# Gate products moved ahead of the phase barrier, and wide matmuls around them and between the first merging groups

**Profile.** The page is one execution under the profiler, slowest core; times in us unless marked ns, Lnnn a source line. Parts: engine busy times, 40 slices in busy tenths (PEclk is TensorE's granted clock), DMA queues, the critical chain, the costliest instruction groups (busy, mean ns, idle before and its releaser), DMA issues.

```text
span 720.7 us, 13138 instructions; the slowest of 8 cores (712.4 to 720.7 us)
## 1 busy us (share of the span) xinstructions
PE 676.7 (94%) x4750; PEld 618.1 (86%) x4750; DVE 506.5 (70%) x927; ACT 449.0 (62%) x1069; POOL 342.0 (47%) x263
## 2 busy tenths in 40 slices
PE   8978899999999899899999999999999999999980
PEld 4757778877877677899999999999999999999970
DVE  3794775366357456143788899888998889888767
ACT  3456551872476373134678787888878787887562
POOL 2432301402020201005677877878788787878315
PEclk9988999999999899857999999999999999999995
DMA  8900004000100350445846755576556865585103
GB/s 202 277 22 1 1 1 137 0 1 32 72 1 0 117 178 1 129 178 149 292 130 221 247 200 188 169 251 233 174 192 193 260 216 181 166 261 152 48 16 124
DMA packets 25218, 97.54 MB, mean 135 GB/s; under 512 B 3250, under 2 KB 3378, under 8 KB 21826
## 3 DMA queue, kind: packets, MB, share of 16 engines
q1 hardware_dynamic: 25122, 96.67, 42.3%
q10 hardware_dynamic: 32, 0.03, 0.0%
HBM read 89.98 MB, written 6.72 MB: 134 GB/s over the span
## 4 chain that ended last, share of the span: by engine, by line
PE 52%; DVE 2%; DMA 2%; issue 1%; ACT 1%; SPq 0%; DVEq 0%
PE ps L1164 24%; PE ps L1177 13%; PE ps L1198 13%; DMA base<-shared_W 2%; DVE out_stats L1510 1%; PE ps L1227 0%; DVE tv_pool L1520 0%; SPq L1075 0%; DVE tv L1527 0%; PE ps L1214 0%; ACT sums L1294 0%; PE ps L1196 0%; DVE products L1534 0%; ACT tv_pool L1282 0%; DVE tv L1534 0%
## 5 line engine op out<-in xcount | busy, mean ns | idle before, releaser
L1379 POOL TENSOR_TENSOR sums<-sums,products 128x512 f32<-128x512 f32 x210 | 273.5, 1329 | 110.9 <-ACT products L1323 97.8
L1164 PE MATMUL ps<-gates,tv 128*128 128x64 f32 x1536 | 192.2, 281 | 0.5 <-DVE ge L1413 0.3
L1164 PEld LDWEIGHTS ps<-gates,tv 128*128 128x128 f32 x1536 | 191.3, 201 | 1.2 <-issue 0.8
L1323 ACT ACTIVATE products<-tv_pool,pool_gates 128x256 f32<-128x256 f32 x420 | 187.6, 505 | 0.3 <-POOL sums L1379 0.3
L1253 ACT CAST w<-ps 128x512 fp32r<-128x512 f32 x98 | 57.4, 586 | 101.2 <-DVE ps L1440 98.9
L1198 PE MATMUL ps<-hid,w 128*128 128x274 f32 x768 | 112.7, 293 | 0.0
L1198 PEld LDWEIGHTS ps<-hid,w 128*128 128x128 f32 x768 | 102.2, 190 | 0.0
L1445 DVE TENSOR_TENSOR w<-ps,w 128x512 fp32r<-128x512 f32 x98 | 67.3, 687 | 24.0 <-ACT w L1253 23.2
L1463 DVE TENSOR_TENSOR acc<-ps,acc 128x546 f32<-128x546 f32 x120 | 83.4, 716 | 0.1
L327 POOL TENSOR_TENSOR h<-h,norm_bias 98x512 f32<-98x512 f32 (+1 forms) x12 | 15.0, 1280 | 136.9 <-DVE rows L783 136.9
L1440 DVE TENSOR_TENSOR ps<-ps,base 128x512 f32<-128x512 f32 x98 | 67.6, 689 | 16.5 <-PE ps L1164 16.2
(11 more groups left out here) (172 smaller groups left out, 941.7 us busy)
## 6 DMA issues: line engine op xcount, KB each, us to landing
tv<-tv_W SPq DMA_DIRECT2D x90, 512.0 KB, 6.9
tv_pool<-tv_W_pool SPq DMA_DIRECT2D x16, 1024.0 KB, 6.4
base<-shared_W SPq DMA_DIRECT2D x16, 512.0 KB, 6.2
x_scratch<-xT SPq DMA_DIRECT2D x2, 1096.0 KB, 6.3
x<-x_scratch SPq DMA_DIRECT2D x2, 1096.0 KB, 14.4
v<-w_qkv SPq DMA_DIRECT2D x2, 1024.0 KB, 19.0
tv<-tv_W SPq DMA_DIRECT2D x1, 2048.0 KB, 12.3
raw_patches<-x SPq DMA_DIRECT2D x3, 588.0 KB
```

The source lines that it names most:

```text
L1164: m = pe.matmul(in_bank(c, k)[:, :, n * STRIPE:(n + 1) * STRIPE], lhs, gates[:], start=True, stop=True)
L1323: nc.scalar.activation(products[:, n // 2 % PRODUCTS, k], tv_pool[tc % 2][:, e], ACT.Copy, scale=pool_gates[:, 2 * pair + k, e:e + 1]).the ...
L1379: nc.gpsimd.tensor_tensor(total, total, products[:, m % PRODUCTS], ALU.add).then_inc(pooled, 1)
```

**Timings so far.**

| | before |
|---|---|
| median of 3 runs | 738.12 us (721.1 to 769.2) |
| profiled execution | 722.45 us, span of its slowest core 720.7 us (cores: 712.4 to 720.7) |
| TensorE busy | 676.7 us, 94% of the span |
| VectorE, ScalarE, GpSimd busy | 70%, 62%, 47% |
| granted TensorE clock, mean of the span | 0.945 of full speed on the slowest core |
| chain that ended last, by engine | PE 52% |
| L1164 merging matmuls, 128x64 | x1536, busy 192.2 us |
| L1177 hidden units, 128x274 | x768, busy 115.0 us |
| L1198 outputs, 128x274 | x768, busy 112.7 us |

**Task.**

```python
g = (jnp.einsum('bsh,eh->bse', relu(x @ gfc1_w.T + gfc1_b), gfc2_w) + gfc2_b).mean(axis=1)   # (32, 8)
W1m = W1 + jnp.einsum('be,efd->bfd', g, tv_W1)      # (32, 2048, 512)
b1m = b1 + g @ tv_b1
W2m = W2 + jnp.einsum('be,edf->bdf', g, tv_W2)      # (32, 512, 2048)
b2m = b2 + g @ tv_b2
h = relu(jnp.einsum('bsd,bfd->bsf', x, W1m) + b1m[:, None, :])
out = jnp.einsum('bsf,bdf->bsd', h, W2m) + b2m[:, None, :]
res = x + out                                        # then layer normalisation
```

**Modification.** The gate products, the VectorE work that makes the gates from them, and the product that spreads them over all partitions stand at the end of the first phase, in front of the barrier. The memory of the four gate tensors is kept over both phases, and the waits of the second phase on the gates are gone. Of the eight wide products at the end of the first phase three are left, and seven others stand among the gate products (two after each of their two sums, one before the spreading product and two after it). In the second phase, four wide products stand ahead of the first merging group, and three after each of the first seven groups, where one stood after six of them.

```diff
@@ prepare_and_attend, tensor engine: moved here from feed_forward
+                def gate_products():
+
+                    for bank, w, r, rows in ((REP_BANK, gfc2_rep, row_rep, P), (GE_BANK, gfc2T, gate_row, E)):
...
+                        t = pe.matmul(ps[0:rows, bank, 0:B], lhs, n_tokens[:], start=False, stop=True)
+                        t.then_inc(mix_mm, 1)
+                        keep_warm(2)
+
+                def spread_gates():
+
+                    pe.wait_ge(gates_ready, 3)
+                    pe.matmul(ps[:, POOL_GATES_BANK, 0:B * E], ones[0:E, :], spread[:].rearrange("e b k -> e (b k)"),
+                              start=True, stop=True).then_inc(mix_mm, 1)
...
                 units(unit)
-                keep_warm(8)
+                keep_warm(3)
+                for p in range(2):
+                    pe.wait_ge(gate_done[p], DC * (TURNS + 1))
+                gate_products()
+                keep_warm(1)
+                spread_gates()
+                keep_warm(2)
@@ prepare_and_attend, vector engine: make_gates and copy_pool_gates moved here unchanged
                 units(unit)
+                make_gates()
+                copy_pool_gates()
@@ feed_forward, tensor engine
+                WARMING, WARM_MERGES = 4, 3
...
                     if c == 0 and k == 0:
                         pe.wait_ge(first_ld, 16 * 4)
-                        pe.wait_ge(gates_ready, 2)
...
-                    if c == 0 and k == POOL_GATES_BANK:
-
-                        pe.wait_ge(gates_ready, 4)
...
-                gate_products()
-
-
+                for _ in range(WARMING):
+                    pe.matmul(ps[:, units(0) - 1, :], ident_r[:], tok_sample, start=True, stop=True)
                 for k in range(units(0)):
                     merge(0, k)
-                    if k == 0:
-                        spread_gates()
-                    elif k < units(0) - 1:
-
-                        pe.matmul(ps[:, units(0) - 1, :], ident_r[:], tok_sample, start=True, stop=True)
+
+                    if k < units(0) - 1:
+                        for _ in range(WARM_MERGES):
+                            pe.matmul(ps[:, units(0) - 1, :], ident_r[:], tok_sample, start=True, stop=True)
                 hidden_units(0, 0)
@@ feed_forward, scalar and vector engines: the waits on gates_ready are dropped
```

More of the change, by code:

```diff
@@ L197, in prepare_and_attend @@
         stats_done = sem("stats_done")
+        mix_mm, gates_ready = sem("mix_mm"), sem("gates_ready")
         def tok_banks(i, p):
@@ L212, in prepare_and_attend @@
         WARM_BANK, EARLY = 0, 7
+        REP_BANK, GE_BANK, POOL_GATES_BANK = 7, 6, 5
         PV_BANKS = [2, 3, 4]
@@ L543, in keep_warm @@
                                   start=True, stop=True)
+                def gate_products():
+                    for bank, w, r, rows in ((REP_BANK, gfc2_rep, row_rep, P), (GE_BANK, gfc2T, gate_row, E)):
+                        flat = "p a b -> p (a b)"
+                        for m in range(DC):
+                            lhs = w[:, m].rearrange(flat) if w is gfc2_rep else w[:, m]
+                            pe.matmul(ps[0:rows, bank, 0:B], lhs, gate_sums_all[:, :, m], start=(m == 0), stop=False)
+                        lhs = r[:].rearrange(flat) if r is row_rep else r[:]
+                        t = pe.matmul(ps[0:rows, bank, 0:B], lhs, n_tokens[:], start=False, stop=True)
[5 more added lines that the diff above has]
+                              start=True, stop=True).then_inc(mix_mm, 1)
                 def unit(i, p, j, has_next, has_second):
@@ L919, in _, with make_gates, copy_pool_gates @@
                 dve.wait_ge(init, 2)
+                def make_gates():
+                    dve.wait_ge(mix_mm, 1)
+                    dve.tensor_tensor(gates[:], stripe_mask[:].unsqueeze(1).to_broadcast([P, B, STRIPE]),
+                                      ps[:, REP_BANK, 0:B].unsqueeze(2).to_broadcast([P, B, STRIPE]),
+                                      ALU.mult).then_inc(gates_ready, 1)
+                    dve.wait_ge(mix_mm, 2)
+                    dve.tensor_scalar(ge[:], ps[0:E, GE_BANK, 0:B], 1.0 / S, None, ALU.mult).then_inc(gates_ready, 1)
+                    dve.wait_ge(gates_ready, 2)
+                    dve.tensor_tensor(spread[:], ge[:].unsqueeze(2).to_broadcast([E, B, E]),
+                                      ident[0:E, 0:E].unsqueeze(1).to_broadcast([E, B, E]), ALU.mult).then_inc(gates_ready, 1)
+                def copy_pool_gates():
+                    dve.wait_ge(mix_mm, 3)
+                    dve.tensor_copy(pool_gates[:], ps[:, POOL_GATES_BANK, 0:B * E]
+                                    .rearrange("p (b e) -> p b e", e=E)).then_inc(gates_ready, 1)
                 def unit(i, p, j, has_next, has_second):
@@ L963, in feed_forward @@
         w2 = [sb(f"w2_{k}", [P, 2, B, D], F32R) for k in range(2)]
[L964 to L967, removed]
         tv_biases, own_biases = sb("tv_biases", [P, CHUNKS + DC, E]), sb("own_biases", [P, CHUNKS + DC])
@@ L1004, in feed_forward @@
             sem("accT_mm"), sem("turned"), sem("centred"), sem("squared_rows"), sem("shifted"), sem("var_ready"), sem("std_ready"), sem("gained"), sem("late_var"), sem("late_std"), sem("scaled"), sem("multiplied"), sem("multiplied_late"), sem("y_ready"), sem("last_ready"), sem("ff_dve"))
-        mix_ld, mix_mm, gates_ready, bias_ready = sem("mix_ld"), sem("mix_mm"), sem("gates_ready"), sem("bias_ready")
+        mix_ld, bias_ready = sem("mix_ld"), sem("bias_ready")
         def merge_bank(c, k):
             return (first_unit(c) + k) % 2 if c else k
-        REP_BANK, GE_BANK, POOL_GATES_BANK = 7, 6, 5
         def hidden_bank(b):
@@ L1315, in make_products @@
                         (tc, e, pair), k = term(n // 2), n % 2
-                        if n == 0:
-                            act.wait_ge(gates_ready, 4)
                         if n % (2 * ADDS) == 0:
@@ L1404, in _ @@
                     mine.done(dve.memset(squares[k][:], 0.0))
[L1406 to L1421, removed]
                 def make_biases():
                     dve.wait_ge(mix_ld, 32)
-                    dve.wait_ge(gates_ready, 4)
                     shape = [P, B, CHUNKS + DC, E]
@@ L1469, in begin_sum @@
                     dve.wait_ge(tv_pool_ld[c % 2], 16 * ((c + 1) // 2))
-                    if c == 1:
-                        dve.wait_ge(gates_ready, 4)
-                    elif c >= 3:
+                    if c >= 3:
                         dve.wait_ge(pool_low, B * (c - 3) + b + 1)
@@ L1535, in scale_and_add @@
                                                  h2[b][0:n, t, :], ALU.mult, ALU.add).then_inc(last_ready, 1)
-                make_gates()
-                copy_pool_gates()
                 make_biases()
@@ L1616, in early_fusion @@
     stripe_mask = kept("stripe_mask", [P, STRIPE])
+    gates = kept("gates", [P, B, STRIPE])
+    pool_gates = kept("pool_gates", [P, B, E])
+    ge = kept("ge", [E, B])
+    spread = kept("spread", [E, B, E])
     with ExitStack() as scope:
```

**Forecast.** The prediction took TensorE, at granted clock 0.50 in the first merging groups, to bound the kernel; 9.2 - 1 + 1.4, close to 10 us, off the profiled 722.45 us gave 712 us, range 707 to 729 us.

**Outcome.** The kernel now needs 1.4% less time.

The changed kernel takes 711.84 us (median of 4 runs, 710.92 at the lowest). Against the kernel before, the ratio is 0.9855, with an interval of 0.9829 to 0.988: 1.45% faster. One run of the changed kernel (729.45 us) and some of the kernel before (median 729.75 us) fell in a slower state that both kernels show now and then, and the ratio leaves those out. The profiled execution took 710.92 us, and the spans of its cores are 703.3 to 709.0 us.

A forecast was written before the change was run, and what follows sets the result against it.

The forecast's parts named there:

- The step that failed: TensorE around the barrier: wide products among gate products, four ahead of the groups, three after each of seven, keep clock up.
- strongest rival: First merging groups: clock falls as before, 19 more wide products add 6 us, later start 1 us; near 729 us.
- a quarter of wide work is too little: First merging groups: they count for little activity, and the wide products' share beside them does not hold the clock.
- Groups and wide products behind the barrier: TensorE's merging stretch: 15.1 us of groups and 6.2 us of wide products, 21.3 us in place of 30.55 us.
- Later start of that stretch: Ahead of the barrier: added products and waits, less five dropped warming products, start the merging stretch about 1 us later.
- First hidden units at full clock: Behind the merging stretch: the first hidden units, 3.09 us at half clock, lose about 1.4 us.
- Nearly all of the saving at the end: Whole kernel: the saving lies on TensorE and the same merges issue the next chunk's loads, so nearly all reaches the end.

**Why the prediction was right, and where its reason was not.**

**The outcome was right.** Forecast were 712 us and a saving close to 10 us, from a clock that stays at its full level behind the barrier. Measured were 711.84 us and a ratio of 0.9855 (0.9829 to 0.988). In the trace of the kernel before, TensorE is busy without a gap for 30 us behind the barrier, at a granted clock of 0.50; in the changed kernel's it is 1.00 in every window there. A merging group takes 1.89 us and not 3.51 us.

**The main cause** is that the granted clock no longer falls around the phase barrier. It is the clock that saves the time, and not the new place of the gate products: in a kernel that leaves them behind the barrier and has twelve wide products there, one core of eight kept 1.00 and had a span of 701.4 us, where the other seven fell and had 721.0 to 723.6 us. (The changed kernel's cores have 703.3 to 709.0 us.)

In these runs the clock held on most cores only with three things together: the gate products ahead of the barrier, wide products among and behind them, and four wide products directly behind the idle time of 1.5 us. Either lot of wide products was left out in a run of its own, with the rest as in the changed kernel, and the gain was lost. The place of the gate products was not varied alone, but the runs that left them behind the barrier, with up to twelve wide products there, lost the gain too. In the table, the last column is where the clock fell in the profiled run.

| what was run | ratio to before | clock in the first eight groups | where it fell |
|---|---|---|---|
| the whole change | 0.9855 (0.9829 to 0.988) | 1.00 on 8 cores | nowhere |
| without the four behind the barrier | 1.0117 (1.0061 to 1.0174) | 0.50 on 7 | in the wide products behind the first group |
| without these four, and one after each of groups two to seven, as before | 1.0017 (1.0001 to 1.0034) | 0.50 on 8 | in the second group |
| gate products moved, all ten wide ones ahead of them and none among or behind | 1.0136 (1.0101 to 1.0171) | 0.50 on 8 | in the idle time at the barrier |
| nothing moved, four wide behind the barrier | 1.0009 (0.9995 to 1.0022) | 0.50 on 8 | in the gate products behind these four |
| nothing moved, four wide behind the barrier and four after each of the two sums of gate products | 1.0044 (1.0025 to 1.0063) | 0.50 on 7 | in the gate products behind the first four |
| nothing moved, four wide behind the gate products, three after each group | 1.0106 (1.0078 to 1.0134) | 0.50 on 7 | in the four wide products, on 8 |
| the change with one wide product after each group | 0.9827 (0.9787 to 0.9867) | 1.00 on 8 | nowhere |
| the change with none between the groups | 0.9836 (0.9796 to 0.9875) | 1.00 on 6, back to 1.00 by 304 us on 2 | on these 2 among the moved gate products |

Wide products directly on both sides of the idle time are not enough. In the two runs that leave the gate products in their place and put four behind the barrier, eight stand directly ahead of the idle time, and the clock fell all the same, while the small products that follow ran. The parts do not add up one by one, so the gain can't be split between them. Which of the seven wide products among and behind the moved gate products are needed was not tried.

The Trainium skill ("TensorE: Matmul & The Clock Gate", Part 1, on the clock gate) puts it this way: "the default state is throttled, and activity releases the throttle." Where busy time in the profile is taken for activity, this trace differs, and the measurement decides: in the kernel before, TensorE is 100% busy in the profile from 300 to 330 us and the clock stays at 0.50. The same part says that the chip's own observation runs freely and isn't started by the program. The run with twelve wide products and the gate products behind the barrier fits this: one core kept 1.00 and the other seven fell, with the same instructions. No run here varied that alignment by itself.

**The step that failed is what the products between the groups do.** The prediction took the moved gate products, the four wide products and the three after each group as one means to keep the clock up, and named no row by which it would stay up; that part of the hit was a guess that came true. It named as its strongest rival that merging groups count for little activity, so that "a quarter of wide work is too little". The clock turned out not to hang on that share. With three after each group but no four in front, seven cores fell. With four in front and none between, six cores ran all eight groups at 1.00, and the two that had fallen earlier came back while only merging groups ran. The four products of about 1 us directly behind the idle time were needed, the wide work between the groups was not.

**The terms of the sum.**

- Groups and wide products behind the barrier (the four, the eight groups, and the three after each of seven): forecast 21.3 us in place of 30.55 us, measured 319.47 - 299.41 = 20.06 us. A wide product in that stretch costs 0.23 us, where 0.25 was taken, and a group with none beside it follows the one before at 1.78 us, where its full 1.89 us was taken though part of it overlaps the next instruction.
- Later start of that stretch: forecast about 1 us, measured (299.41 - 292.70) - (299.64 - 294.10) = 1.2 us.
- First hidden units at full clock: forecast 1.4 us, measured 3.09 - 1.77 = 1.3 us. From their start to the end of the span 1.0 us was saved in all.
- Nearly all of the saving at the end: forecast, and so it was. 9.3 us are found up to the first hidden units and 1.0 us behind that, 10.3 us in all, and the ratio says 10.5 us.

**The rival was priced too low.** If the clock had fallen, 729 us were named, with a further wide product at 0.33 us. Between two groups at half clock, three wide products in place of one make 4.69 us of 3.84 us, so that each costs (4.69 - 3.84) / 2 = 0.43 us. With 19 of them that is 8 us and not 6 us, and the run that fell on all cores with all of them in place (the gates moved but no wide product among them) took 732.65 us, above the top of the forecast's range.

**What came behind.** With fewer wide products between the groups the kernel isn't measurably faster (0.9827 and 0.9836 against 0.9855, the intervals overlap), though 14 or 21 products less, at 0.23 us each, should save 3.2 or 4.8 us. With none between, the slowest core waited 2.30 us for the next chunk's weights, and the clock was at 0.50 behind that wait: the next group took 3.68 us and the next hidden units 3.09 us. With one between, the wait on the slowest core was 0.21 us; with three, there was none. So on that core about 2 us of the wide products lie where it would else wait for the load. Whether an earlier load would give the rest wasn't tried.

**What to carry to other kernels.**

Look at the granted clock beside the busy time: an engine that is 100% busy at 0.50 loses half its speed, and the cause can lie several microseconds ahead, at a barrier or in a run of tiny products. Here the clock held with the tiny products moved ahead of the barrier, wide products among and behind them, and four wide products directly behind the idle time. Wide products directly on both sides of the idle time, with the tiny ones left behind it, did not do. In every run that lacked one of the three the gain was lost, and the time was up to 1.4% above that of the kernel before. Test each group of warming products by taking it out alone, and on all cores: in three of these experiments one core of the eight in the profiled run kept or regained its clock while seven did not, so a single core says little.

**What the runs showed of the hardware.**

- Merging groups of 128x64 f32 matmuls, which keep TensorE busy, did not bring the clock back from 0.50 in 30 us with one wide product after each, nor with three on 15 of 16 cores (two runs; the sixteenth had the clock back in the first group, ahead of the first three); yet behind four wide products at 1.00 they kept it at 1.00 for all eight groups with none. That they begin at 1.00 is not enough: without the four, it fell in the second group on eight cores of eight.
- In the kernel before, the clock came back on every core within 4 us of the start of the first hidden units (128x274).
- On two cores it came back from 0.50 at about 302 us in a stretch of four wide products (2.05 us) behind the idle time and merging groups alone. On the eight cores of the run with the same four products, none among the moved gate products, and three after each group, it did not. What tells these apart is open.
- On the slowest core of the run with no wide products between the groups, idle time of 2.30 us behind a full-clock stretch of merging groups and one set of hidden units was followed by half clock. Another core of that run idled 1.10 us at the same point and went on at 1.00.
